# A three-layer tower on eight cores: new orders of its pieces on every engine, and six instead of twelve weight tiles decoded on GpSimd

## The chip, the cores and the metric

One Trainium2 chip, all 8 cores. The metric is the device time of the slowest core in microseconds, less is better. Each core computes two of the 16 images with the same program; the cores exchange nothing.

## The reference

Input `x` is (16, 192, 64, 2): 16 images, 192 tokens, 64 complex coefficients. Three layers follow one another on `h` (16, 192, 512).

```
# 1 token layer: a bank of 64 decaying complex exponentials per token
dtA = A * dt                       # A = -exp(inv_A_real) + 1j * A_imag
C   = B * x * (exp(dtA) - 1) / A
h   = 2 * real(sum_n C[n] * exp(dtA[n] * l)),  l = 0..511
# 2 gated delta rule on layernorm(h): 16 heads, key width 16, value width 32
q, k, v = silu(causal_conv4(x @ W)); q, k normalised per head
beta = 2 * sigmoid(..);  g = -exp(A_log) * softplus(..)
per token: S *= exp(g); delta = (v - k S) * beta; S += k delta; o = q S
h += (rmsnorm(o) * silu(gate)) @ o_w.T
# 3 feed-forward on layernorm(h), weights as 4-bit codes with a scale per 128 inputs
h += rmsnorm_rows((silu(x @ Wg) * (x @ Wu)) @ Wd)       # inner width 1408
```

## The kernel before

The 192 tokens are taken in three pieces of 64 (`NCH`); with two images a piece fills 128 partitions. All matmuls are float32. A piece `c` passes through these steps, each a function per engine:

- *token layer*: VectorE evaluates angles and powers (`widths`, `turns`, `angles`, `grown`, `weighted`, `params`) and doubles a table of exponentials in eight parts (`build(c, 0)` to `build(c, 7)`, lines 741 to 744); ScalarE gives sines (`sines`, `trig`), squares (`powers`) and side tables (`params`); TensorE multiplies the table (`tokens(c, half)`, line 1330: half 0 needs parts up to 5, half 1 up to 7), ScalarE evacuates (`evac`), VectorE transposes into rows (`rows_`) and takes layer norm statistics (`stats`, line 798), GpSimd the inverse root (`root`, line 1044), ScalarE normalises (`centred`, line 1133).
- *front of the delta rule*: TensorE transposes (`normalise`) and projects (`logits`, `project`, `opened` for the gate); ScalarE copies and applies the first tap (`taken`), VectorE convolves (`conv`, line 808); `keys`, `norms`, `widen`, `spread`, `decays`, `betas`, `expand`, `products`, `masked`, `relate` form the scaled keys, decays and the triangular system of each block of 16 tokens; `invert` inverts it on VectorE, `turned` (ScalarE, line 1238) and `factors` lay it out.
- *recurrence*: four steps `s` per piece, each a chain TensorE `recur`, VectorE `solve` (line 930), TensorE, ScalarE `recur` (line 1245), TensorE, VectorE `carry` (line 941); then `squares`, `output`, and the output projection `attend` (8 wide matmuls, then VectorE line 964).
- *feed-forward*: `lifted` and `second` normalise and transpose; `hidden(c, j)`, j = 0 to 5, is 32 matmuls (16 for j = 5), a SiLU on ScalarE (line 1276) and a product on VectorE (line 974); `down_first` (12 wide matmuls) and `down` (10) follow, then the final norm.
- *weights of the feed-forward*: 27 tiles in 9 loads `q` of 4, 4, 4, 4, 4, 4, 1, 1, 1. SP loads the codes into two buffers in turn (load q waits until load q - 2 is decoded), VectorE unpacks them (`unpack(q)`), and each tile is multiplied by its scales, on GpSimd (`codes`, line 1034) for the first `POOL_TILES[q]` tiles and on VectorE (`scale`, line 788) for the others. `hidden(0, j)` waits for the first `NEEDED[j]` loads.

Each engine runs its pieces in an order written out by hand: `dve_order`, `act_order`, `pe_order`, `pool_order`, `sp_order`. A piece waits for semaphores of other engines, and everything behind it on its engine waits with it. TensorE's waits for free PSUM banks are counted from these orders by `counted`, so they follow when an order changes.

In the orders before, `build(1, .)` is spread over recurrence 0 (four parts) and after it (four); `build(2, .)` stands whole after `down(0)`; `hidden(0, j)` is woven into the front of piece 1 on all engines, `hidden(1, j)` into the front and the recurrence of piece 2, and `hidden(2, j)` comes last, alone.

Of the kernel before, what the change touches and what calls it, by code (L numbers as in the profile page):

```python
# [24 lines left out]
NS = TC // SUB  # L25
# [37 lines left out]
POOL_TILES = [4, 4, 1, 1, 1, 1, 0, 0, 0]  # L63
# [3 lines left out]
WEIGHTS = 3  # L67


def program(nc, ins, out):  # L70
# [9 lines left out]
    with ctx:  # L80
# [115 lines left out]
        def dve_order(widths, turns, angles, inverse, grown, weighted, params, build, rows_, stats, unpack, scale, codes, conv, logits, rates_, expand,  # L196
# [50 lines left out]
            unpack(2)  # L247
            rates_(1)
            scale(2, 0, DVE_TILES[2])
            hidden(0, 0)  # L250
            conv(1, 0)
            masked(1)
            conv(1, 1)
            hidden(0, 1)
            expand(1)
            unpack(3)
            relate(1)
            hidden(0, 2)
            invert(1)
            scale(3, 0, DVE_TILES[3])  # L260
            hidden(0, 3)
            factors(1)
            hidden(0, 4)
            solve(1, 0)
            unpack(4)
            carry(1, 0)
            hidden(0, 5)
            solve(1, 1)
            scale(4, 0, 2)
            carry(1, 1)  # L270
            solve(1, 2)
            scale(4, 2, DVE_TILES[4])
            carry(1, 2)
            solve(1, 3)
            unpack(5)
            carry(1, 3)
            scale(5, 0, 1)
            squares(1)
            scale(5, 1, DVE_TILES[5])
            output(1)  # L280
            codes(6)
            codes(7)
            codes(8)
            angles(2)
            attend(1)
            down(0)
            params(2)
            for part in range(8):
                build(2, part)
            hidden(1, 0)  # L290
            rows_(2)
            stats(2, 0)
            hidden(1, 1)
            logits(2)
            rates_(2)
            conv(2, 0)
            masked(2)
            conv(2, 1)
            expand(2)
# [1233 lines left out]
```

## Time and profile before

| | us |
|---|---|
| median of 3 runs | 402.95 |
| all three | 405.06, 402.52, 402.95 |
| the profiled execution | 403.62 |
| its span on the slowest core (5) | 401.8 |
| spans of cores 0 to 3 | 399.7, 397.0, 397.5, 396.9 |
| spans of cores 4 to 7 | 400.6, 401.8, 400.7, 400.2 |
| mean granted TensorE clock of core 5 | 0.825 |

A profile is one execution; its durations are set against its own 403.62 us. Times in a timeline count from the first instruction of the span. PE is TensorE, DVE VectorE, ACT ScalarE, POOL GpSimd, SP the engine that issues the transfers. PEclk is the share of 2.4 GHz that TensorE was granted; 0.50 is 1.2 GHz. A timeline row merges equal instructions and gives the idle time before them and what ended it; "issue" means that nothing in the profile was waited for. A table by stage gives for each stretch its length and the busy time, with the number of instructions, of TensorE (matmuls), TensorE (weight loads), VectorE, ScalarE and GpSimd, in this order, then the granted clock, the busy share of the DMA engines and the GB/s that they moved.

### The profile page before, as it was taken

The page shows a single profiled execution, that of the slowest core. Times are in us where ns is not written, and L with a number is a line of the kernel's source. Part 1 is how long each engine was busy: PE and PEld are TensorE (multiplying, and loading weights), DVE is VectorE, ACT ScalarE, POOL GpSimd, SP SyncE. Part 2 cuts the span into 40 slices and gives each one's busy share as a digit, 9 for nine tenths or more (in the row PEclk, how much of TensorE's full clock was granted, in tenths as well). Part 3 has the DMA queues.
Part 4 walks back from the last instruction along what each step waited for, and adds up shares of the span by engine and source line. Part 5 has one row for each costly group of instructions (what it writes and reads, how often), then busy time and mean ns, then how long its engine had stood idle before and what let it go on. Part 6 is the DMA issues. An engine that isn't in the chain of part 4 may idle for free. (4 is left out here: it accounts for less than half of the span.)

```text
span 401.8 us, 8740 instructions; the slowest of 8 cores (396.9 to 401.8 us)
## 1 busy us (share of the span) xinstructions
PE 218.5 (54%) x3684; PEld 177.8 (44%) x3684; DVE 238.6 (59%) x616; ACT 107.0 (27%) x230; POOL 39.4 (10%) x65
## 2 busy tenths in 40 slices
PE   0001108860055629577777395538569077959992
PEld 0000007740044329457766232538549075428960
DVE  5899999985945957247864575974632912230100
ACT  3221105475002052452200305023661101212100
POOL 2600059200000021001010101001000000010000
PEclk9999999895555677968998589858959769997997
DMA  7970002400000000200020130100000000000000
GB/s 175 294 176 3 2 0 27 84 2 0 0 3 6 0 2 2 39 0 3 1 42 27 20 77 2 27 2 2 0 2 2 0 2 6 2 26 2 2 0 26
DMA packets 6968, 10.91 MB, mean 27 GB/s; under 512 B 2192, under 2 KB 3472, under 8 KB 6928
## 3 DMA queue, kind: packets, MB, share of 16 engines
q1 hardware_dynamic: 6928, 10.35, 11.2%
q8 instruction: 29, 0.48, 0.5%
q14 instruction: 11, 0.09, 0.1%
HBM read 9.55 MB, written 0.79 MB: 26 GB/s over the span
## 5 line engine op out<-in xcount | busy, mean ns | idle before, releaser
L1318 PE MATMUL ps<-x2T,wgu 128*128 128x128 f32 x528 | 74.3, 309 | 9.0 <-DVE wgu L788 3.4
L1318 PEld LDWEIGHTS ps<-x2T,wgu 128*128 128x128 f32 x528 | 72.0, 223 | 10.7 <-DVE wgu L788 3.6
L974 DVE TENSOR_TENSOR hid<-sg,ps 128x256 f32<-128x256 f32 (+1 forms) x18 | 7.2, 398 | 70.0 <-ACT sg L1276 70.0
L1330 PE MATMUL ps<-tab 128*32 128x32 f32 x384 | 5.8, 228 | 52.0 <-DVE tab L744 52.0
L1330 PEld LDWEIGHTS ps<-tab 128*32 128x32 f32 x384 | 5.1, 140 | 53.3 <-issue 37.3
L1318 PE MATMUL ps<-xT,wqkv 128*128 128x128 f32 x192 | 25.9, 304 | 0.0
L1318 PEld LDWEIGHTS ps<-xT,wqkv 128*128 128x128 f32 x192 | 25.5, 219 | 0.0
L1313 PE MATMUL ps<-consts,xn 128*128 128x128 f32 x24 | 5.8, 385 | 33.0 <-ACT xn L1133 22.7
L1066 ACT ACT_TABLE_LOAD x18 | 23.1, 1283 | 1.0 <-PEq L1479 0.7
L1276 ACT ACTIVATE sg<-ps 128x256 f32<-128x256 f32 (+1 forms) x18 | 6.5, 363 | 61.8 <-PE ps L1318 61.8
L808 DVE SCALAR_TENSOR_TENSOR cv<-cb,consts,cv 128x128 f32<-128x128 f32 x72 | 20.6, 349 | 3.5 <-ACT cv L1163 2.9
L1406 PE MATMUL ps<-arena 32*32 32x32 f32 x256 | 5.2, 222 | 28.9 <-DVE arena L930 24.6
L1460 PE MATMUL ps<-wdn,hid 128*128 128x512 f32 x36 | 18.1, 657 | 2.8 <-DVE wdn L788 2.8
L1313 PEld LDWEIGHTS ps<-consts,xn 128*128 128x128 f32 x24 | 3.7, 191 | 35.5 <-ACT xn L1133 23.4
L1034 POOL TENSOR_TENSOR wgu<-code,scales 128x704 f32<-128x704 fp8e4 x10 | 15.2, 1548 | 37.4 <-DVE code L781 37.4
L1126 ACT ACTIVATE ex<-ps,consts 128x256 f32<-128x256 f32 x12 | 6.9, 678 | 39.4 <-PE ps L1330 39.4
L1406 PEld LDWEIGHTS ps<-arena 32*32 32x32 f32 x256 | 4.0, 132 | 30.0 <-DVE arena L930 25.6
L1318 PE MATMUL ps<-wo,arena 128*128 128x512 f32 x24 | 13.6, 719 | 4.3 <-DVE arena L960 4.3
L1245 ACT ACTIVATE arena<-ps 128x128 f32<-128x128 f32 x12 | 3.3, 277 | 43.5 <-PE ps L1406 43.5
L1468 PE MATMUL ps<-wdn,hid 128*128 128x512 f32 x30 | 13.5, 599 | 0.8 <-issue 0.8
L1044 POOL TENSOR_SCALAR stat<-stat 128x1 f32<-128x1 f32 x6 | 1.3, 222 | 124.1 <-DVE stat L799 124.0
L1318 PE MATMUL ps<-xT,wg 128*128 128x128 f32 x96 | 13.4, 307 | 0.0
(210 smaller groups left out, 457.5 us busy)
## 6 DMA issues: line engine op xcount, KB each, us to landing
wqkv<-in_wqkv SPq DMA_DIRECT2D x1, 2048.0 KB, 13.8
code<-in_gup SPq DMA_DIRECT2D x8, 176.0 KB, 5.1
code<-in_dnp SPq DMA_DIRECT2D x5, 256.0 KB, 3.7
wg<-in_wg SPq DMA_DIRECT2D x1, 1024.0 KB, 21.1
wo<-in_wo SPq DMA_DIRECT2D x1, 1024.0 KB, 11.8
out<-htok SPq DMA_DIRECT2D x24, 32.0 KB, 1.7
scales<-in_gus SPq DMA_DIRECT2D x32, 22.0 KB, 5.0
wdn<-in_x SPq DMA_DIRECT2D x1, 384.0 KB, 6.4
```

Of the source, the lines that this page charges most:

```text
L808: i = dve.scalar_tensor_tensor(rows(cv[:, m, :]), cb[:, m, :, q:q + TC], taps[:, m, q:q + 1], rows(cv[:, m, :]), ALU.mult, ALU.add)
L974: dve.tensor_tensor(hid[:, m:m + w, :].rearrange("p m r -> p (m r)"), sg[:, n % 2, 0:w * P], ps[:, 4 + n % 2, 2 * P:(2 + w) * P], ALU.mult ...
L1034: pool.tensor_tensor(tile, value, scales[:, q % 2, 0:tile.shape[-1]], ALU.mult).then_inc(pool_decoded, 1)
L1066: act.preload_act_table_set(name)
L1126: i = act.activation(ex[:, :, h, q8].rearrange("p l q -> p q l"), ps[:, 0, :].rearrange("p (q l) -> p q l", l=NB)[:, q8, :], ACT.Copy, sca ...
L1276: act.activation(sg[:, n % 2, 0:w * P], ps[:, 4 + n % 2, 0:w * P], ACT.Silu, scale=FP8_SCALE).then_inc(f_sg, 1)
L1313: i = pe.transpose(dst[:, k * P:(k + 1) * P], src[:, k * P:(k + 1) * P], ident)
L1318: i = pe.matmul(dst, left(k), right(k), start=(k == 0), stop=(k == n - 1))
L1330: i = pe.matmul(ps[32 * s:32 * s + 32, 0, col:col + NB], e[:, 2:4].rearrange("p r e -> p (r e)"), e[:, 0:2].rearrange("p r e -> p (r e)"), ...
L1406: i = pe.matmul(ps[part, 7, P + DV * u:P + DV * u + DV], tri[c][part, NS * u + s, :], resid[part, u, :], start=True, stop=True)
L1460: pe.matmul(ps[:, 6, :], hid[:, k, :], wdn[:, k, :], start=(k == 0), stop=False)
L1468: i = pe.matmul(ps[:, 6, :], hid[:, k, :], wdn[:, k, :], start=False, stop=(k == KF - 1))
```

## The change

`POOL_TILES` takes all four tiles of load 0 and two of load 1 away from GpSimd. All four compute engines get a new order of the same pieces; each piece does what it did, with two waits that were implied by the old order now written out (`params` on VectorE waits for `expand` of the piece before, TensorE's `opened` for its inputs), `invert` closing with a wait for its own end, and `codes` on GpSimd taking a range of tiles. On VectorE the removed lines of the middle part are the same pieces at their old places; they are left out below.

```diff
-POOL_TILES = [4, 4, 1, 1, 1, 1, 0, 0, 0]
+POOL_TILES = [0, 2, 1, 1, 1, 1, 0, 0, 0]
@@ dve_order
             grown(0)
+            widths(1)
             weighted(0)
             params(0)
-            for part in range(8):
-                build(0, part)
+            build(0, 0)
...
+            build(0, 4)
+            inverse(1)
+            turns(1)
+            build(0, 5)
+            build(0, 6)
+            build(0, 7)
             unpack(0)
-            widths(1)
+            scale(0, 0, 2)
             rows_(0)
             stats(0, 0)
-            unpack(1)
-            inverse(1)
-            turns(1)
             grown(1)
+            weighted(1)
             logits(0)
-            weighted(1)
+            angles(1)
             rates_(0)
             conv(0, 0)
-            masked(0)
+            scale(0, 2, 4)
+            unpack(1)
+            scale(1, 0, 1)
             conv(0, 1)
-            angles(1)
             expand(0)
             params(1)
+            masked(0)
             relate(0)
...
             carry(0, 0)
+            scale(1, 1, 2)
             solve(0, 1)
             build(1, 1)
             carry(0, 1)
+            build(1, 2)
             solve(0, 2)
-            build(1, 2)
+            build(1, 3)
             carry(0, 2)
             solve(0, 3)
-            build(1, 3)
+            build(1, 4)
+            build(1, 5)
             carry(0, 3)
             squares(0)
             output(0)
-            for part in range(4, 8):
-                build(1, part)
+            build(1, 6)
+            build(1, 7)
+            unpack(2)
             attend(0)
             rows_(1)
             stats(1, 0)
+            scale(2, 0, 3)
+            unpack(3)
+            scale(3, 0, 2)
             logits(1)
+            scale(3, 2, 3)
+            unpack(4)
+            scale(4, 0, 1)
             rates_(1)
+            conv(1, 0)
+            scale(4, 1, 2)
+            angles(2)
+            conv(1, 1)
+            expand(1)
+            masked(1)
             hidden(0, 0)
+            relate(1)
+            invert(1)
             hidden(0, 1)
+            params(2)
+            factors(1)
+            solve(1, 0)
             hidden(0, 2)
+            scale(4, 2, 3)
+            unpack(5)
+            scale(5, 0, 2)
             hidden(0, 3)
+            build(2, 0)
+            build(2, 1)
             carry(1, 0)
+            scale(5, 2, 3)
             solve(1, 1)
+            build(2, 2)
             carry(1, 1)
             solve(1, 2)
+            unpack(6)
             carry(1, 2)
+            hidden(0, 4)
             solve(1, 3)
+            scale(6, 0, 1)
+            unpack(7)
             carry(1, 3)
             squares(1)
+            scale(7, 0, 1)
+            hidden(0, 5)
             output(1)
+            build(2, 3)
+            build(2, 4)
+            build(2, 5)
             attend(1)
+            build(2, 6)
+            build(2, 7)
+            unpack(8)
+            scale(8, 0, 1)
             rows_(2)
             stats(2, 0)
+            hidden(1, 0)
             hidden(1, 1)
+            down(0)
+            conv(2, 0)
+            conv(2, 1)
             logits(2)
             rates_(2)
...
-            hidden(1, 4)
...
-            hidden(1, 5)
...
             carry(2, 3)
+            hidden(1, 4)
+            hidden(1, 5)
             squares(2)
             output(2)
+            attend(2)
+            hidden(2, 0)
             down(1)
@@ pool_order
-            codes(0)
-            codes(1)
+            codes(1, 0, 1)
+            codes(1, 1, 2)
+            codes(2, 0, 1)
             root(0, 1)
             root(1, 0)
-            codes(2)
-            codes(3)
-            codes(4)
-            codes(5)
+            codes(3, 0, 1)
+            codes(4, 0, 1)
+            codes(5, 0, 1)
@@ act_order
+            trig(0)
             sines(0)
-            trig(0)
...
             taken(0, 0)
+            trig(1)
             widen(0)
+            keys(0)
+            taken(0, 1)
+            norms(0)
+            powers(1)
             decays(0)
+            opened(0)
+            params(1)
             expand(0)
             values(0)
...
+            trig(2)
             expand(1)
+            turned(1)
             values(1)
+            opened(1)
+            params(2)
             hidden(0, 2)
-            opened(1)
-            turned(1)
             hidden(0, 3)
+            recur(1, 0)
+            recur(1, 1)
             hidden(0, 4)
@@ pe_order
+            tokens(1, 0)
             attend(0)
-            tokens(1, 0)
             tokens(1, 1)
...
             project(1, 1)
+            opened(1)
+            norms(1)
             spread(1)
             hidden(0, 0)
-            norms(1)
             betas(1)
+            products(1)
             hidden(0, 1)
-            products(1)
             hidden(0, 2)
-            opened(1)
             hidden(0, 3)
+            recur(1, 0)
             hidden(0, 4)
-            recur(1, 0)
             hidden(0, 5)
...
+            attend(1)
+            tokens(2, 0)
             down_first(0)
-            attend(1)
+            second(1)
+            tokens(2, 1)
             down(0)
-            second(1)
             hidden(1, 0)
-            tokens(2, 0)
-            tokens(2, 1)
             hidden(1, 1)
             normalise(2)
-            logits(2)
             project(2, 0)
             project(2, 1)
+            logits(2)
+            hidden(1, 2)
+            norms(2)
+            opened(2)
+            betas(2)
             spread(2)
-            norms(2)
-            betas(2)
             products(2)
-            opened(2)
-            hidden(1, 2)
             hidden(1, 3)
+            hidden(1, 4)
+            hidden(1, 5)
             recur(2, 0)
...
@@ params of VectorE
+                dve.wait_ge(g_kb, 2 * c)
@@ invert
+                dve.wait_ge(k_inv, c + 1)
@@ codes of GpSimd
-            def codes(q):
+            def codes(q, first_, last_):
-                for tile, value in coded(q)[:POOL_TILES[q]]:
+                for tile, value in coded(q)[first_:last_]:
@@ opened of TensorE
+                pe.wait_ge(b_xT, 2 * (c + 1))
+                pe.wait_ge(weights_in, 16 * WEIGHTS)
```

## Rows read from the trace of the kernel before

**Rows 1.** The page, part 1: busy us (share of span) x instructions, by engine.

```profile
PE 218.5 (54%) x3684; PEld 177.8 (44%) x3684; DVE 238.6 (59%) x616; ACT 107.0 (27%) x230; POOL 39.4 (10%) x65
```

**Rows 2.** Busy table by stage, columns: us, length, busy us (instructions), PEclk, DMA, GB/s.

```profile
0.00:60.65 60.65, 2.16 (x128) 1.93 (x128) 52.32 (x147) 12.07 (x31) 15.10 (x36) 1.00 0.42 108
60.65:110.75 50.10, 22.48 (x282) 20.48 (x282) 42.40 (x116) 24.07 (x54) 12.08 (x8) 0.76 0.13 23
110.75:132.95 22.20, 11.36 (x608) 9.82 (x608) 12.89 (x30) 3.51 (x8) 0.00 (x0) 0.50 0.02 4
132.95:147.97 15.02, 8.86 (x140) 4.41 (x140) 12.57 (x20) 4.24 (x7) 2.09 (x6) 0.73 0.00 1
147.97:206.22 58.25, 42.37 (x442) 39.38 (x442) 35.63 (x98) 19.15 (x40) 3.06 (x2) 0.85 0.08 14
206.22:231.78 25.56, 14.24 (x627) 11.63 (x628) 12.25 (x31) 5.07 (x10) 2.30 (x2) 0.71 0.12 27
231.78:276.61 44.83, 27.82 (x225) 19.05 (x223) 32.94 (x65) 8.88 (x21) 2.65 (x7) 0.79 0.10 20
276.61:322.78 46.17, 27.54 (x346) 24.98 (x346) 25.20 (x85) 19.03 (x38) 0.00 (x0) 0.81 0.00 1
322.78:352.99 30.21, 25.57 (x678) 18.37 (x678) 6.59 (x19) 4.17 (x10) 0.00 (x0) 0.89 0.01 3
...
363.00:401.80 38.80, 31.24 (x198) 25.63 (x198) 3.30 (x8) 4.13 (x9) 0.55 (x1) 0.90 0.03 8
```

**Rows 3.** Timeline of POOL, columns: start us, duration us, engine, line, operation, [idle before].

```profile
59.30 0.23 POOL L1044 TENSOR_SCALAR stat<-stat 128x1 f32<-128x1 f32 x1
...
60.58 12.15 POOL L1034 TENSOR_TENSOR wgu<-code,scales 128x704 f32<-128x704 fp8e4 x8
```

**Rows 4.** Groups on DVE, 60.5 to 72.9 us: busy us, mean ns | idle before.

```profile
L679 DVE SCALAR_TENSOR_TENSOR wdn<-wdn 128x128 f32<-128x128 f32 x3 | 3.3, 1091 | 0.1
...
L698 DVE SCALAR_TENSOR_TENSOR wdn<-wdn 128x128 f32<-128x128 f32 x1 | 1.0, 976 | 0.0
```

**Rows 5.** Groups by form, whole span, DVE; the last from the page, part 5.

```profile
L744 DVE TENSOR_TENSOR tab<-ps,scr 128x512 f32<-128x512 f32 x12 | 8.3, 692 | 0.4
...
L788 DVE TENSOR_TENSOR wgu<-code,scales 128x704 f32<-128x704 fp8e4 x6 | 5.0, 885 | 0.0
...
L932 DVE TENSOR_TENSOR arena<-arena 128x128 f32<-128x128 f32 x12 | 3.4, 282 | 0.0
...
L1034 POOL TENSOR_TENSOR wgu<-code,scales 128x704 f32<-128x704 fp8e4 x10 | 15.2, 1548 | 37.4 <-DVE code L781 37.4
```

**Rows 6.** Timeline of DVE: four long waits, and the ends of params(2) to build(2).

```profile
94.57 0.27 DVE L719 TENSOR_TENSOR tab<-power,angle 128x64 f32<-128x64 f32 x1 [5.72 <-issue]
...
167.69 0.42 DVE L974 TENSOR_TENSOR hid<-sg,ps 128x256 f32<-128x256 f32 x1 [7.47 <-ACT sg L1276]
...
182.24 0.42 DVE L974 TENSOR_TENSOR hid<-sg,ps 128x256 f32<-128x256 f32 x1 [6.44 <-ACT sg L1276]
...
250.46 0.26 DVE L719 TENSOR_TENSOR tab<-power,angle 128x64 f32<-128x64 f32 x1
...
268.70 0.42 DVE L974 TENSOR_TENSOR hid<-sg,ps 128x256 f32<-128x256 f32 x1
...
308.72 0.42 DVE L974 TENSOR_TENSOR hid<-sg,ps 128x256 f32<-128x256 f32 x1 [10.44 <-ACT sg L1276]
```

**Rows 7.** Timeline of PE: two projections of 8 wide matmuls, a stall, hidden blocks.

```profile
133.01 6.30 PE L1318 MATMUL ps<-wo,arena 128*128 128x512 f32 x8 [4.33 <-DVE arena L960]
...
224.62 0.53 PE L1406 MATMUL ps<-arena 32*32 32x32 f32 x19 [3.43 <-issue]
...
269.73 6.25 PE L1318 MATMUL ps<-x2T,wgu 128*128 128x128 f32 x32
...
353.04 3.70 PE L1318 MATMUL ps<-wo,arena 128*128 128x512 f32 x8
...
363.00 21.79 PE L1318 MATMUL ps<-x2T,wgu 128*128 128x128 f32 x176 [0.69 <-ACT x2T L1267]
```

More of the change, by code:

```diff
@@ L278, in dve_order @@
             squares(1)
-            scale(5, 1, DVE_TILES[5])
+            scale(7, 0, 1)
+            hidden(0, 5)
             output(1)
[L281 to L284, printed above, removed]
+            build(2, 3)
+            build(2, 4)
+            build(2, 5)
             attend(1)
[L286 to L290, printed above, removed]
+            build(2, 6)
+            build(2, 7)
@@ L314, in dve_order @@
             carry(2, 3)
+            hidden(1, 4)
+            hidden(1, 5)
             squares(2)
             output(2)
+            attend(2)
+            hidden(2, 0)
             down(1)
-            attend(2)
-            for j in range(6):
-                hidden(2, j)
+            hidden(2, 1)
+            hidden(2, 2)
+            hidden(2, 3)
+            hidden(2, 4)
+            hidden(2, 5)
             down(2)
@@ L352, in act_order @@
             columns(0)
-            powers(1)
             gates(0)
             taken(0, 0)
+            trig(1)
             widen(0)
+            keys(0)
+            taken(0, 1)
+            norms(0)
+            powers(1)
             decays(0)
-            taken(0, 1)
-            keys(0)
-            norms(0)
+            opened(0)
+            params(1)
             expand(0)
             values(0)
-            opened(0)
-            trig(1)
-            params(1)
             turned(0)
-            for s in range(NS):
-                recur(0, s)
+            recur(0, 0)
+            recur(0, 1)
+            recur(0, 2)
+            recur(0, 3)
             output(0)
@@ L397, in act_order @@
             output(1)
-            trig(2)
+            evac(4)
             lifted(1)
+            evac(5)
+            second(1)
+            centred(2)
             down(0)
-            params(2)
-            second(1)
             hidden(1, 0)
-            evac(4)
-            evac(5)
-            centred(2)
             hidden(1, 1)
             columns(2)
+            taken(2, 0)
+            taken(2, 1)
+            keys(2)
+            hidden(1, 2)
             gates(2)
             widen(2)
-            taken(2, 0)
+            norms(2)
             decays(2)
-            taken(2, 1)
-            keys(2)
-            norms(2)
+            hidden(1, 3)
+            values(2)
+            hidden(1, 4)
             expand(2)
-            values(2)
+            turned(2)
             opened(2)
-            hidden(1, 2)
-            hidden(1, 3)
-            turned(2)
             recur(2, 0)
-            hidden(1, 4)
             recur(2, 1)
+            recur(2, 2)
             hidden(1, 5)
-            recur(2, 2)
             recur(2, 3)
             output(2)
-            down(1)
             lifted(2)
             second(2)
-            for j in range(6):
-                hidden(2, j)
+            hidden(2, 0)
+            down(1)
+            hidden(2, 1)
+            hidden(2, 2)
+            hidden(2, 3)
+            hidden(2, 4)
+            hidden(2, 5)
             down(2)
@@ L442, in pe_order @@
             project(0, 1)
-            spread(0)
             opened(0)
             norms(0)
+            spread(0)
             betas(0)
             products(0)
-            for s in range(NS):
-                recur(0, s)
+            recur(0, 0)
+            recur(0, 1)
+            recur(0, 2)
+            recur(0, 3)
+            tokens(1, 0)
             attend(0)
-            tokens(1, 0)
             tokens(1, 1)
@@ L895, in invert @@
                             i = dve.tensor_reduce(dst[:, g], pr[:, g], X, ALU.add)
-                            if size == 8 and dst is to:
+                            if size == 8 and last:
                                 i.then_inc(k_inv, 1)
```

63 lines of the change are left out of this document (23 added, 40 removed).

## The prediction

> **What bounds the kernel now.** I read the page first: no engine is full; TensorE and VectorE are each busy for little more than half of the span [rows 1]. So the kernel is bound by who waits for whom, and the span is best read as a chain of stages. The busy table by stage [rows 2] is cut at eleven milestones: layer norm of piece 0 begins (60.65), first `solve` (110.75), `output(0)` ends (132.95), layer norm of piece 1 begins (147.97), `solve(1, 0)` (206.22), `output(1)` ends (231.78), the transposes of `normalise(2)` (276.61), `solve(2, 0)` (322.78), `output(2)` ends (352.99), the last piece's hidden layer begins (363.00), end. The reader is to see three kinds of stage: VectorE alone works (the first, 52.3 of 60.65 us, and 231.78 to 276.61, 32.9 of 44.83); a recurrence, where four engines hand over small tiles (four short rows, TensorE at its low clock of 1.2 GHz, granted 0.50); and stages where both engines have much work and yet wait in turn (147.97 to 206.22: TensorE 42.4, VectorE 35.6 of 58.25). Only the last, 38.8, is filled by TensorE.
>
> Then the timelines say which waits are avoidable. VectorE stands idle 5.72, 7.47, 6.44 and 10.44 us at four places [rows 6]: its next instruction in program order needs a late result, and independent work lies behind it. Eight weight tiles on GpSimd [rows 3] fall on VectorE's busiest time.
>
> **The change, stage by stage.** Durations without a group are those that the same piece had in the timeline before. Nothing is computed differently; only six 128x704 decodes move from GpSimd (1.55 us each) to VectorE (0.885 us) [rows 5], 5.3 us more of VectorE. The price of leaving them on GpSimd: while its eight ran, VectorE operations between SBUF tiles took 1091 and 976 ns (first and last of seven groups [rows 4]) against 282 ns elsewhere for the 128x128 shape [rows 5]. The nine operations of the seven groups took 11.3 us where their shapes cost 2.4: 8.9 lost. Those that read or write PSUM lost nothing. The Trainium skill says the same (SBUF — State Buffer, "Who interferes with whom": a VectorE operation with two SBUF inputs and a GpSimd operation reading SBUF exclude each other); by that rule the six remaining tiles, too, block in every place where they meet such work. From the rows I charge that: 2.4 us for the two of piece 1, 1.5 and 1.15 for those of pieces 3 and 4, 1.15 for piece 5, none for piece 2's (it meets `attend`, which reads PSUM).
>
> *0 to layer norm 0: 60.65 becomes 56.8.* `stats(0, 0)` ended at 50.7, but its `root` on GpSimd began only at 59.30 [rows 3], behind `weights(1)`, which waits for the reciprocal of `inverse(1)`. Now `inverse(1)` and `turns(1)` (3.2 us) come before, and two decodes (1.7): 50.7 + 3.2 + 1.7 - 0.3 = 55.3; `root` 1.4.
>
> *To the first solve: 50.1 becomes 44.8.* Less 8.9 of blocking, less the 5.72 wait [rows 6] (`trig(1)` stood behind `expand`, `values` and `opened` on ScalarE and now stands near the front). Plus what moves in: two decodes 1.7, `unpack(1)` 2.1, one decode 0.9, 2.3 more of `grown(1)`, and blocking 2.4. ScalarE's `params(1)` now waits for `relate(0)` with `expand(0)` and `values(0)` queued behind it; `factors(0)` and `recur(0, 0)` wait for those, but the 7.2 us of `invert(0)` cover them (3.5 us of work). Without that cover it would cost 3.5.
>
> *Recurrence 0: 22.2 becomes 22.5.* Six build parts instead of four lie in its gaps, where VectorE waits for TensorE anyway; of the two before `carry(0, 3)` 0.3 shows at `squares(0)`. Without that cover two parts would cost 4.1.
>
> *Output 0 to layer norm 1: 15.0 becomes 13.0.* A build part is three operations of about 0.69 [rows 5]. With two left instead of four, the output projection is late next: 6.3 at the low clock [rows 7], then `tokens(1, 1)` 0.8, evacuation 1.3, `rows_` and `stats` 3.3, `root` 1.3.
>
> *To solve(1, 0): 58.25 becomes 44.5.* `hidden(0, 0)` no longer stands ahead of `conv(1, 0)` on VectorE (7.47), nor `hidden(0, 1)` ahead of `expand(1)` (6.44) [rows 6]. TensorE's 42.4 [rows 2] lose `hidden(0, 4)` (3.8 for 32 matmuls, from 176 in 21.79 [rows 7], rounded down from 4.0), 38.6 remain. I leave 5.9 idle: 4.1 because `hidden(0, 3)` needs VectorE's `hidden(0, 1)`, now behind the 7.2 us of `invert(1)`, and 1.8 for hand-overs. VectorE takes in `unpack(4)`, decodes, `angles(2)`, `params(2)` and blocking, 41.6 in all, so both engines are near full. It is the tightest stage.
>
> *Solve(1, 0) to output 1: 25.56 becomes 25.4.* `carry(1, 0)` now has 8.4 us of VectorE work ahead of it, two build parts among them; `recur(1, 1)` waits for it. TensorE fills that with `hidden(0, 4)` and `(0, 5)`, 5.7. So 9.7 for the first step, 6.2 for two, 8.1 from the last `solve` to the end of `output` as in piece 0, 1.4 for stalls of instruction issue (one took 3.43 here [rows 7], bounds 0 and 3.4).
>
> *To normalise(2): 44.83 becomes 27.8.* Before, 18.2 us of `params(2)` and `build(2)` (250.46 to 268.7 [rows 6]), 2.75 of `angles(2)` and most of `unpack`/`scale` 6 to 8 stood here on VectorE. Five build parts (10.3) remain. Now TensorE's queue is the limit: attend 6.3, tokens 1.9, `down_first` 6.5, transposes 0.7, `down` 4.6, two hidden pairs 7.6, 0.2.
>
> *To solve(2, 0): 46.17 becomes 39.1.* The 10.44 wait for `hidden(1, 2)` ahead of `relate(2)` goes [rows 6]. But `hidden(1, 2)` and `opened(2)` now lie on TensorE ahead of `betas(2)`: columns 1.5, projections 7.4, logits 1.1, hidden 4.5, norms 1.5, opened 4.5, betas and spread 2.1, decays and `gam` 1.3, masks and relate 4.0, invert and one hidden 7.7, factors 3.5.
>
> *Recurrence 2: 30.21 becomes 18.5.* `hidden(1, 4)`, `(1, 5)` and `down_first(1)` stood between its steps; of the 25.57 us of matmuls there [rows 2] some 13 were theirs. Three bare steps 10.4, then 8.1. *To the last hidden layer: 10.0 becomes 11.8*, as the rest of `down_first(1)` is late for `attend(2)`. *Tail: 38.8* in the same order (`down(1)` slips behind `hidden(2, 0)` where it finds room).
>
> Sum: 56.8 + 44.8 + 22.5 + 13.0 + 44.5 + 25.4 + 27.8 + 39.1 + 18.5 + 11.8 + 38.8 = 343.0. Such a sum sees no unplanned stall, so I add 3, about one issue stall like that of 3.43 [rows 7] (bounds: none, and three of them): span 346. The profiled execution took 403.62 for a span of 401.8, and the median was 402.95: the time is span plus 1.8, **348 us**, 14% faster.
>
> **Rivals.**
> *Low clock on the way of piece 2 (364).* Thirty-two matmuls took 6.25 us after an idle stretch [rows 7] and 4.0 in the tail. Some 208 of them stand on the path between `normalise(2)` and `solve(2, 0)`; 6.5 blocks x 2.4 = 16. For it: that stage ran at 0.81 granted. Against: the new queue ahead of it is dense.
> *Better (336).* No stall, VectorE's `hidden(0, 1)` not late, TensorE at 2.4 GHz throughout: 12 less.
> *Only the front gains (393).* If pieces 1 and 2 are bound by hand-overs that I misread, only 3.9 + 5.3 + 2.0 - 0.3 = 10.9 remain. Against: four idle rows name their cause.
> *Slower: the small matmuls keep the clock down (410).* With the builds gone from between, attend, `down_first` and the hidden pairs follow straight on a recurrence at 0.50. The output projection took 6.30 at 1.2 GHz and 3.70 at 2.4 [rows 7], a factor of 1.7. Some 180 us of matmul busy time lies after 132.95 [rows 2]. The 55 us of gain are gone when 79 of them fall to the low level (79 x 0.7 = 55); at 88, 410. Against: in each stage rich in matmuls the grant rose to 0.85 or more before. The Trainium skill (TensorE: Matmul & The Clock Gate, "What's actually happening") has activity release the throttle; by it the denser queue would sooner raise the grant than lower it, which I trust in part.
> *The change does nothing:* orders are what each engine executes, so this could be only if all waits were equal; 1%.
>
> **How the numbers follow.** Forecast case, 338 to 358: 0.60. Low clock in piece 2, 358 to 370: 0.17. Better, 332 to 338: 0.08. Front only, or anything from 370 to 399: 0.10. No change: 0.02. Slower: 0.03. The range 332 to 370 holds the first three, 0.85. One per cent is about what a measurement of this kernel can tell from no change: faster 0.95, same 0.02, slower 0.03.
>
> **What would show it.** Right: layer norm 0 on ScalarE at 57, the first `solve` (line 930 moved with the code) near 102, `solve(1, 0)` near 182, transposes of `normalise(2)` near 235, last hidden layer near 304; VectorE's waits of 7.47 and 10.44 gone; VectorE busy within 3 us of before. Wrong: VectorE idle over 5 us ahead of `hidden(0, 1)` or `params(2)`; TensorE idle over 10 us between `hidden(0, 2)` and `recur(1, 1)`, waiting for the state of `carry(1, 0)`; 32 hidden matmuls over 5 us in pieces 0 and 1; SBUF operations of VectorE over 1 us beside the GpSimd tiles of pieces 3 to 5.

## The result and the profile after

The changed kernel takes **345.17 us** (median of 4 runs, 344.32 to 345.49) against 403.81 of the kernel before (4 runs beside it, 402.52 to 405.06): ratio 0.8545, interval 0.8508 to 0.8581. The profiled execution took 345.44 for a span of 343.6. Repeated later on another chip it gave 345.16 (343.17 to 345.92). Some executions had a die at a lower clock and were longer: most of the last group of experiments below, there by up to 14 us, and two of the four of the kernel with hidden blocks between the steps of recurrence 2; of these kernels only the executions without it are given there, two each.

The page of the changed kernel, parts 1 and 2:

```profile
PE 208.4 (61%) x3684; PEld 169.6 (49%) x3684; DVE 237.9 (69%) x622; ACT 102.3 (30%) x228; POOL 34.4 (10%) x59
...
PEclk9999999996555556599969855999999955899997
```

VectorE is busy as long as before (237.9 against 238.6 [rows 1]) in a span 58 us shorter, GpSimd is busy 5.0 less. TensorE's busy time fell by 10 with the same 3684 matmuls, so part of them ran at a higher clock. The busy table by stage of the changed kernel, cut at the same eleven milestones as [rows 2]. Its columns: us, length, busy us (instructions) of PE, PEld, DVE, ACT and POOL, PEclk, DMA share, GB/s:

```profile
0.00:56.55 56.55, 2.17 (x128) 1.93 (x128) 49.09 (x139) 11.74 (x32) 15.03 (x35) 1.00 0.42 115
56.55:101.34 44.79, 21.07 (x282) 19.57 (x282) 42.50 (x128) 23.86 (x54) 3.74 (x2) 0.76 0.06 13
101.34:124.77 23.43, 12.66 (x672) 10.81 (x672) 17.71 (x37) 4.56 (x10) 0.00 (x0) 0.50 0.16 27
124.77:139.12 14.35, 8.36 (x76) 3.89 (x76) 13.16 (x21) 2.49 (x3) 4.75 (x7) 0.62 0.01 1
139.12:182.99 43.87, 37.51 (x410) 35.81 (x410) 38.98 (x113) 21.77 (x50) 3.88 (x2) 0.82 0.10 19
182.99:210.68 27.69, 15.44 (x656) 13.86 (x656) 21.05 (x45) 3.96 (x10) 1.66 (x1) 0.72 0.18 46
210.68:236.74 26.06, 24.95 (x227) 15.51 (x228) 17.16 (x28) 7.18 (x11) 2.63 (x6) 0.90 0.01 2
236.74:273.27 36.53, 29.91 (x396) 28.16 (x394) 25.93 (x86) 16.45 (x37) 0.55 (x1) 1.00 0.03 9
273.27:293.96 20.69, 15.10 (x613) 11.19 (x614) 6.58 (x19) 3.68 (x9) 0.00 (x0) 0.52 0.02 4
293.96:306.69 12.73, 11.87 (x30) 5.13 (x28) 1.57 (x4) 1.94 (x3) 1.05 (x3) 0.98 0.00 0
306.69:343.60 36.91, 29.36 (x198) 23.75 (x198) 4.20 (x10) 4.72 (x11) 1.09 (x2) 0.94 0.06 15
```

Set beside the prediction, in its order (the letters are used below):

| stage | before | predicted | after | after minus predicted |
|---|---|---|---|---|
| A, to layer norm 0 | 60.65 | 56.8 | 56.55 | -0.2 |
| B, to solve(0, 0) | 50.10 | 44.8 | 44.79 | 0.0 |
| C, recurrence 0 | 22.20 | 22.5 | 23.43 | +0.9 |
| D, to layer norm 1 | 15.02 | 13.0 | 14.35 | +1.4 |
| E, to solve(1, 0) | 58.25 | 44.5 | 43.87 | -0.6 |
| F, to the end of output(1) | 25.56 | 25.4 | 27.69 | +2.3 |
| G, to normalise(2) | 44.83 | 27.8 | 26.06 | -1.7 |
| H, to solve(2, 0) | 46.17 | 39.1 | 36.53 | -2.6 |
| I, to the end of output(2) | 30.21 | 18.5 | 20.69 | +2.2 |
| J, to the last hidden layer | 10.01 | 11.8 | 12.73 | +0.9 |
| K, tail | 38.80 | 38.8 | 36.91 | -1.9 |
| sum | 401.8 | 343.0 | 343.6 | +0.6 |

The gain lies where VectorE had waited ahead of independent work: E gave 14.4, G 18.8, H 9.6, I 9.5. The waits of 7.47, 6.44, 5.72 and 10.44 [rows 6] are gone: between layer norm 0 and the last piece's hidden layer the longest waits of VectorE are 6.96, for `attend(2)`, and 5.16. Timeline of TensorE, changed kernel, excerpts (start us, duration us, engine, line, operation, [idle before <- releaser]; L1359 is L1318 of before):

```profile
111.20 0.33 PE L1444 MATMUL ps<-arena 32*32 32x32 f32 x8 [1.95 <-issue]
...
124.83 6.55 PE L1359 MATMUL ps<-wo,arena 128*128 128x512 f32 x8 [2.87 <-DVE arena L1001]
...
175.71 6.71 PE L1359 MATMUL ps<-x2T,wgu 128*128 128x128 f32 x32 [3.49 <-DVE hid L1015]
...
195.49 0.21 PE L1465 MATMUL ps<-arena 32*32 32x32 f32 x1 [1.20 <-issue]
200.35 0.47 PE L1454 MATMUL ps<-arena 32*32 32x32 f32 x18 [1.57 <-issue]
203.84 0.53 PE L1449 MATMUL ps<-arena 32*32 32x32 f32 x20 [0.84 <-issue]
...
246.27 3.84 PE L1359 MATMUL ps<-x2T,wgu 128*128 128x128 f32 x32
...
277.45 0.43 PE L1444 MATMUL ps<-arena,tab 32*32 32x32 f32 x16 [1.19 <-issue]
284.88 0.26 PE L1465 MATMUL ps<-arena,tab 32*32 32x32 f32 x1 [0.49 <-issue]
288.38 0.48 PE L1454 MATMUL ps<-arena,tab 32*32 32x32 f32 x19 [0.20 <-issue]
289.70 7.75 PE L1503 MATMUL ps<-wdn,hid 128*128 128x512 f32 x12
...
306.69 19.92 PE L1359 MATMUL ps<-x2T,wgu 128*128 128x128 f32 x176 [0.69 <-ACT x2T L1308]
```

To be seen: the forecast idle time ahead of `hidden(0, 3)` (4.1 expected, 3.49 found), the stalls that no engine explains ("issue") inside the recurrences, and blocks of one shape at two speeds: 32 hidden matmuls in 3.84 with the granted clock at 1.00, and in 6.71 after the idle stretch, with a granted clock of 0.55 over that block.

Timeline of VectorE, changed kernel: `conv(0, 0)`, which met no GpSimd tile, then three places that met one, and the first `solve` of piece 1.

```profile
68.26 3.58 DVE L848 SCALAR_TENSOR_TENSOR cv<-cb,consts,cv 128x128 f32<-128x128 f32 x12
...
76.47 6.01 DVE L848 SCALAR_TENSOR_TENSOR cv<-cb,consts,cv 128x128 f32<-128x128 f32 x12
...
140.99 3.02 DVE L828 TENSOR_TENSOR wgu<-code,scales 128x704 f32<-128x704 fp8e4 x2
...
147.57 1.13 DVE L870 TENSOR_SCALAR arena<-arena 128x16 f32<-128x16 f32 x1
...
182.98 0.29 DVE L971 TENSOR_TENSOR arena<-ps,arena 128x128 f32<-128x128 f32 x1 [1.89 <-PE ps L1444]
```

Timeline of GpSimd, changed kernel: the two tiles of load 1, then the root of piece 1's layer norm (`root(1, 0)`, three operations; the expectation on it below counts it as the second, behind `root(0, 1)`).

```profile
75.71 3.74 POOL L1075 TENSOR_TENSOR wgu<-code,scales 128x704 f32<-128x704 fp8e4 x2 [19.20 <-DVE code L821]
...
136.74 0.69 POOL L1085 TENSOR_SCALAR stat<-stat 128x1 f32<-128x1 f32 x1 [2.21 <-DVE stat L839]
137.51 1.06 POOL L1087 TENSOR_TENSOR stat<-stat,consts 128x1 f32<-128x1 f32 x1
138.67 0.42 POOL L1089 TENSOR_SCALAR stat<-stat 128x1 f32<-128x1 f32 x1
```

`conv(0, 1)` (76.47) took 6.01 where `conv(0, 0)` took 3.58: 2.4, as charged. `root(1, 0)` took 2.35 from start to end, where I had reckoned with 1.3: the difference was not charged, and is taken up below.

### The profile page after: what moved, and what is told of

Read it like the earlier page. It is cut to its first block, busy times and chain, and to the rows that moved or that the text cites. A ratio compares the mean times of both kernels' runs of the same rounds, so it can differ in the third digit from the quotient of the medians.

```text
span 343.6 us, 8743 instructions; the slowest of 8 cores (338.8 to 343.6 us)
## 1 busy us (share of the span) xinstructions
PE 208.4 (61%) x3684; PEld 169.6 (49%) x3684; DVE 237.9 (69%) x622; ACT 102.3 (30%) x228; POOL 34.4 (10%) x59
## 4 chain that ended last, share of the span: by engine, by line
DVE 40%; PE 34%; issue 15%; ACT 6%; POOL 1%; DMA 1%; DVEq 0%; POOLq 0%; SPq 0%; ACTq 0%
PE ps L1359 19%; PE ps L1503 4%; DVE cv L848 4%; DVE tab L784 3%; DVE scr L932 2%; DVE scr L782 2%; DVE ps L781 2%; PE ps L1449 2%; PE ps L1454 2%; PE ps L1465 2%; DVE wgu L828 1%; PE ps L1511 1%; PE ps L1444 1%; PE ps L1464 1%; DMA wdn<-in_coef 1%
## 5 line engine op out<-in xcount | busy, mean ns | idle before, releaser
L1359 PE MATMUL ps<-x2T,wgu 128*128 128x128 f32 x528 | 64.3, 284 | 7.5 <-DVE hid L1015 4.9
L1359 PEld LDWEIGHTS ps<-x2T,wgu 128*128 128x128 f32 x528 | 62.7, 199 | 9.1 <-issue 7.7
L1371 PEld LDWEIGHTS ps<-tab 128*32 128x32 f32 x384 | 4.8, 132 | 49.4 <-issue 45.0
L1359 PE MATMUL ps<-xT,wqkv 128*128 128x128 f32 x192 | 26.4, 307 | 0.8 <-ACT xT L1183 0.8
L848 DVE SCALAR_TENSOR_TENSOR cv<-cb,consts,cv 128x128 f32<-128x128 f32 x72 | 23.3, 383 | 5.1 <-ACT cv L1204 4.7
L1359 PEld LDWEIGHTS ps<-xT,wqkv 128*128 128x128 f32 x192 | 25.9, 223 | 1.0 <-ACT xT L1183 1.0
L1359 PE MATMUL ps<-wo,arena 128*128 128x512 f32 x24 | 16.4, 846 | 7.3 <-DVE arena L1001 7.3
L1503 PE MATMUL ps<-wdn,hid 128*128 128x512 f32 x36 | 18.5, 668 | 0.0
L1075 POOL TENSOR_TENSOR wgu<-code,scales 128x704 f32<-128x704 fp8e4 x4 | 7.5, 1880 | 72.6 <-DVE code L821 72.6
L1359 PEld LDWEIGHTS ps<-wo,arena 128*128 128x128 f32 x24 | 6.4, 277 | 15.6 <-issue 8.1
L784 DVE TENSOR_TENSOR tab<-ps,scr 128x512 f32<-128x512 f32 (+1 forms) x18 | 11.8, 657 | 0.6
L782 DVE TENSOR_TENSOR scr<-tab,ps 128x512 f32<-128x512 f32 x18 | 12.2, 680 | 0.0
```

The costliest lines, as they stand in the source:

```text
L782: go(dve.tensor_tensor(m2, e[:, :, :, lo - m:lo], b, ALU.mult))
L784: return dve.tensor_tensor(e[:, :, :, lo + m:lo + 2 * m], m1, m2, ALU.subtract)
L848: i = dve.scalar_tensor_tensor(rows(cv[:, m, :]), cb[:, m, :, q:q + TC], taps[:, m, q:q + 1], rows(cv[:, m, :]), ALU.mult, ALU.add)
L1075: pool.tensor_tensor(tile, value, scales[:, q % 2, 0:tile.shape[-1]], ALU.mult).then_inc(pool_decoded, 1)
L1359: i = pe.matmul(dst, left(k), right(k), start=(k == 0), stop=(k == n - 1))
L1371: i = pe.matmul(ps[32 * s:32 * s + 32, 0, col:col + NB], e[:, 2:4].rearrange("p r e -> p (r e)"), e[:, 0:2].rearrange("p r e -> p (r e)"), ...
```

## The experiments

Two theories at the outset. One, that of the prediction: the gain is the waits taken out of VectorE's queue, piece by piece, and the tiles moved off GpSimd matter little. The rival: the tiles matter much, because their blocking sat on the path to the first `solve`, and the orders gain little without them. Eleven runs follow, of nine further kernels, the changed kernel again and one of the nine again, in three groups, each with the kernel before beside it. Only the second group has the changed kernel beside the others on the same chip.

**All tiles back on GpSimd, new orders.**

```diff
-POOL_TILES = [0, 2, 1, 1, 1, 1, 0, 0, 0]
+POOL_TILES = [4, 4, 1, 1, 1, 1, 0, 0, 0]
@@ dve_order
-            scale(0, 0, 2)
-            scale(0, 2, 4)
-            scale(1, 0, 1)
-            scale(1, 1, 2)
@@ pool_order
-            codes(1, 0, 1)
-            codes(1, 1, 2)
+            codes(0, 0, 4)
+            codes(1, 0, 4)
```

> The new orders, with GpSimd again decoding 12 tiles (all of loads 0 and 1). Theory (orders carry the gain, the tiles next to nothing): VectorE saves six decodes of 0.885 us = 5.3 and pays for blocking by eight tiles (8.9 before) in place of two (2.4 in the changed kernel, conv(0, 1) at 6.0 instead of 3.6): +1.2 us before the first solve, so 346 to 347, ratio 0.857 to the kernel before. Rival (the tiles are what counts): the front loses the 8.9 us again, 352 or more.

Measured 346.61 (346.05 to 347.22), 0.8575 of the kernel before. Layer norm 0 begins at 55.00 and the first `solve` at 103.50, against 56.55 and 101.34. In the mean of all eight cores the first `solve` comes at 103.45 and at 101.44. So with the new orders the moved tiles are worth 2 us at the first `solve` and some 1.4 in the time, the latter across two chips. Most of the gain is the orders'.

**Only the tiles, old orders** (the new constant and, in the old orders, `scale(0, 0, 4)` behind `unpack(0)` and `scale(1, 0, 2)` behind `unpack(1)`).

> The old orders, with six tiles only on GpSimd; the others follow their unpack on VectorE. Theory: 5.3 us of decodes come in ahead of the layer norm of piece 0, the blocking falls from 8.9 to some 2.2, so -1.4 us: 402. Rival: half of the gain of the front comes from the tiles alone, 396 or less.

Measured 404.01 (403.02 to 405.63), ratio 1.0022 with the interval 0.9993 to 1.0051: nothing, where I had expected a gain of 1.4. This expectation missed. Timeline of VectorE, then of GpSimd and ScalarE, in this kernel:

```profile
55.74 1.69 DVE L790 TENSOR_TENSOR wgu<-code,scales 128x704 f32<-128x704 fp8e4 x2
...
57.67 0.95 DVE L643 RECIPROCAL wdn<-wdn 128x128 f32<-128x128 f32 x1
```

```profile
58.71 0.46 POOL L1016 TENSOR_TENSOR wdn<-wdn 128x128 f32<-128x128 f32 x1 [41.44 <-DVE wdn L643]
```

```profile
65.30 0.81 ACT L1135 ACTIVATE xn<-htok,stat 128x512 f32<-128x512 f32 x1 [4.52 <-POOL stat L1050]
```

In the old order the decodes stand ahead of the reciprocal of piece 1, GpSimd's `weights(1)` waits for it, and `root(0, 0)` stands behind `weights(1)`: layer norm 0 comes at 65.30 instead of 60.65, 4.6 later. The stretch from there to the first `solve` (111.92) shrinks from 50.1 to 46.6, as two tiles block where eight did. One paid for the other, to 1.2 us at the first `solve`. By these rows the two parts of the change need each other at this spot, and the new place of `inverse(1)` makes the moved tiles affordable; no run moved `inverse(1)` alone.

**Only the front** (the new orders up to recurrence 0, the old ones from there) and **only the rest** (old orders and twelve tiles up to the first `solve`, the new ones from there).

> The new orders up to the first solve (line 930 of before) with the new tile split, the old orders behind it. Theory (stages add up): first solve at 101.3 instead of 110.75, all stages behind it as before, 394. Rival (the front's gain is given back at piece 1, where VectorE waits anyway): 400 or more.

> The old orders up to the first solve, with 12 tiles on GpSimd, and the new orders behind it. Theory (stages add up): 58.2 us of span gained in all, 9.4 of them in the front, so 48.8 here: 355. Rival (the stages hang together, the rest gains only because the front has worked ahead): 365 or more.

Front alone: 394.47 (393.15 to 396.09), ratio 0.9748, first `solve` at 101.04. Rest alone: 353.96 (353.11 to 354.12), ratio 0.8752, first `solve` at 110.96. Beside 403.36 of the kernel before in this group the two gain 8.9 and 49.4, together 58.3, and the whole change gained 403.81 - 345.17 = 58.6, on the next group's chip 401.35 - 345.16 = 56.2. Within these 2 us the two parts add up, as the prediction's sum assumed; that they meet the first figure to 0.3 is luck. The rival "only the front gains" falls: the front is 15%.

**The three build parts out of recurrence 1 again.**

```diff
             hidden(0, 3)
-            build(2, 0)
-            build(2, 1)
             carry(1, 0)
...
             solve(1, 1)
-            build(2, 2)
...
             output(1)
+            build(2, 0)
+            build(2, 1)
+            build(2, 2)
             build(2, 3)
```

> The changed kernel with build(2, 0) to build(2, 2) taken out of recurrence 1 and put behind output(1). Theory: inside recurrence 1 they were nearly free (TensorE has hidden(0, 4) and (0, 5) to do until 190.8 while VectorE's carry(1, 0) came at 191.5, so 0.7 comes back), while behind output(1) they make VectorE the bound: tokens(2, 0) stands ahead of down_first(0) in TensorE's queue and has to wait for 5.4 us more of VectorE. Net +4 to +5 us on the changed kernel: 349 to 350. Rival (they cost in the recurrence what they save behind it): within 1 us of the changed kernel, 344 to 346.

Measured 348.19 (346.56 to 348.84), 3.0 above the changed kernel beside it and some 1 to 2 below what I expected. Timeline of TensorE in this kernel:

```profile
204.93 5.84 PE L1359 MATMUL ps<-wo,arena 128*128 128x512 f32 x8 [4.42 <-DVE arena L1001]
216.44 1.08 PE L1371 MATMUL ps<-tab 128*32 128x32 f32 x64 [5.67 <-DVE tab L784]
217.45 6.42 PE L1503 MATMUL ps<-wdn,hid 128*128 128x512 f32 x12
```

From the first `solve` to the end of `output(1)` the recurrence takes 24.4, against 27.4 in the changed kernel of this group, 3.0 less. But then TensorE stands idle 5.67 for the tables, and `down_first` after it takes 6.42 where it takes 5.39 without the idle stretch. So the builds in `carry(1, 0)`'s way do cost the recurrence 3, and are still in the better place: without them there, `normalise(2)` comes at 236.5 against 235.4, and the first `solve` of piece 2, in the mean of the eight cores, at 273.6 against 270.3, about the 3.0 of the time. Where the other 2 us between these two milestones go was not traced.

**Hidden blocks between the steps of recurrence 2, as before the change.**

```diff
@@ pe_order
-            hidden(1, 4)
-            hidden(1, 5)
             recur(2, 0)
+            hidden(1, 4)
             recur(2, 1)
+            hidden(1, 5)
             recur(2, 2)
```

(with VectorE's and ScalarE's parts placed accordingly)

> The changed kernel with hidden(1, 4) and hidden(1, 5) put back between the steps of recurrence 2 on TensorE, ScalarE and VectorE, as in the kernel before. Theory (work on the chain costs its length): 5.7 us of matmuls enter the recurrence, the stage from solve(2, 0) to the end of output(2) grows from 20.7 to 25 or more; ahead of the recurrence nothing is won, VectorE's invert and factors are the bound there. +4 to +6 us: 349 to 351. Rival (they keep the clock up and pay for themselves): the granted clock of that stage rises from 0.52 to 0.8 or more, down_first(1) falls from 7.75 to 5.4 us and each step by some 0.7, so +1 or less: 346 at most.

Measured 346.92 and 349.58, in the mean 3.1 above, with a spread of 2.7 between them: a loss, but a little under the 4 to 6 that I expected. Timeline of VectorE, this kernel: the first and the last `solve` and the end of `output(2)`.

```profile
270.17 0.29 DVE L971 TENSOR_TENSOR arena<-ps,tab 128x128 f32<-128x128 f32 x1 [0.20 <-DVE tab L959]
...
288.98 0.29 DVE L971 TENSOR_TENSOR arena<-ps,tab 128x128 f32<-128x128 f32 x1 [0.74 <-PE ps L1444]
...
296.68 0.69 DVE L1001 TENSOR_TENSOR arena<-arena,gate 128x512 f32<-128x512 f32 x1
```

From the first `solve` to the end of `output` 27.2 here, 20.3 in the changed kernel of this group (272.11 to 292.45): 6.9 more. The first `solve` is 1.9 earlier, and the clock gives a little back: the granted clock of the stretch is 0.79 against 0.58, the last step took 2.82 against 3.97, and `down_first(1)` 6.51 against 7.20. So the large matmuls between the small ones did go with a higher clock, as the rival had it, yet cost more than they returned.

**A combined order**, from what the traces of the changed kernel showed: VectorE's `hidden(0, 1)` ahead of `invert(1)` (against the 3.49 idle), `params(2)` behind `solve(1, 0)`, one decode and no build ahead of `carry(1, 0)`, the other decodes and the builds spread over the later steps, and on TensorE `hidden(0, 4)` ahead of `recur(1, 0)`, and `down_first(0)` and the first two blocks of `hidden(1, .)` further ahead, with ScalarE's order to match. The main lines:

```diff
@@ dve_order
             relate(1)
-            invert(1)
             hidden(0, 1)
-            params(2)
+            invert(1)
+            hidden(0, 2)
             factors(1)
             solve(1, 0)
-            hidden(0, 2)
+            params(2)
+            hidden(0, 3)
             scale(4, 2, 3)
+            carry(1, 0)
+            solve(1, 1)
             unpack(5)
-            scale(5, 0, 2)
-            hidden(0, 3)
...
             build(2, 0)
-            build(2, 1)
-            carry(1, 0)
...
-            solve(1, 1)
-            build(2, 2)
...
             solve(1, 3)
...
+            build(2, 1)
...
             output(1)
+            build(2, 2)
@@ pe_order
-            recur(1, 0)
             hidden(0, 4)
+            recur(1, 0)
...
+            down_first(0)
             tokens(2, 0)
-            down_first(0)
             second(1)
+            hidden(1, 0)
             tokens(2, 1)
+            hidden(1, 1)
             down(0)
-            hidden(1, 0)
-            hidden(1, 1)
```

> An attempt at a better order in piece 1. Edits to the changed kernel: VectorE does hidden(0, 1) ahead of invert(1) and hidden(0, 2) right behind it, params(2) behind solve(1, 0), and only two build parts inside recurrence 1, not ahead of carry(1, 0); TensorE does hidden(0, 4) ahead of recur(1, 0), and down_first(0), hidden(1, 0) and hidden(1, 1) ahead of the pieces that wait for VectorE; ScalarE's order follows. Theory: TensorE no longer idles 3.49 us ahead of hidden(0, 3), which at the low clock took 6.7 us instead of 3.7, solve(1, 0) comes 1.7 earlier and recur(1, 1) 5.3 earlier; what moves behind output(1) lies beside TensorE's 26 us of matmuls. 340. Rival (the stage is bound by VectorE's work as a whole, which stays the same): 344 to 346. A mistake in my order (a piece late for TensorE behind output(1)) would show as 347 or more.

> The changed kernel itself once more, as the measure for the three others of this call: 345 us.

Measured **341.68** (340.65 to 342.57) against 345.16 (343.17 to 345.92) of the changed kernel on the same chip: 1.0% faster, the two ranges apart, and faster than both kernels of this case; I had expected 340. Timelines of this kernel, of TensorE and then of VectorE:

```profile
165.37 11.53 PE L1360 MATMUL ps<-x2T,wgu 128*128 128x128 f32 x96
178.51 3.81 PE L1360 MATMUL ps<-x2T,wgu 128*128 128x128 f32 x32 [1.61 <-DVE hid L1016]
182.25 0.45 PE L1445 MATMUL ps<-arena 32*32 32x32 f32 x32
```

```profile
182.88 0.29 DVE L972 TENSOR_TENSOR arena<-ps,arena 128x128 f32<-128x128 f32 x1 [1.47 <-PE ps L1445]
...
189.16 0.29 DVE L972 TENSOR_TENSOR arena<-ps,arena 128x128 f32<-128x128 f32 x1 [2.17 <-PE ps L1445]
```

The idle 3.49 is gone (96 hidden matmuls in one stretch of 11.53), but the first `solve` of piece 1 is no earlier (182.88; in the mean of the eight cores 181.4 against 181.3), since TensorE comes to `recur(1, 0)` only after `hidden(0, 4)`. What it wins is the step after: 6.3 from `solve(1, 0)` to `solve(1, 1)`, where the changed kernel of that group took 9.5 (182.31 to 191.78), and 23.4 instead of 27.4 to the end of `output(1)`. Several edits went in together, and no run took them apart.

**Two refinements.** `root(1, 0)` took 2.35 while VectorE decoded beside it. In the kernel with the new front alone VectorE stands idle beside it; its timeline of GpSimd:

```profile
136.97 0.21 POOL L1080 TENSOR_SCALAR stat<-stat 128x1 f32<-128x1 f32 x1 [2.41 <-DVE stat L834]
137.27 0.56 POOL L1082 TENSOR_TENSOR stat<-stat,consts 128x1 f32<-128x1 f32 x1
137.93 0.26 POOL L1084 TENSOR_SCALAR stat<-stat 128x1 f32<-128x1 f32 x1
```

Two kernels try the cause and TensorE's order in the combined one:

```diff
@@ dve_order, both kernels
             stats(1, 0)
-            scale(2, 0, 3)
             unpack(3)
+            scale(2, 0, 3)
@@ pe_order, second kernel, on top of the combined order
-            hidden(0, 4)
             recur(1, 0)
+            hidden(0, 4)
```

> The changed kernel with one edit: on VectorE unpack(3) (two operations with one tensor input, then one with two, 2.0 us) comes ahead of scale(2, 0, 3) (three 128x704 decodes with two SBUF inputs), so that other work runs beside the second root of piece 1 on GpSimd. Theory: the three 128x1 operations of that root took 2.35 us instead of the usual 1.3 because VectorE's decodes with two SBUF inputs ran beside them. Then they take 1.3 to 1.6 us here, the second layer norm of piece 1 begins about 1 us earlier, and the time falls by 0 to 1 us, 344.5. Rival: the root is slow there for a reason of its own (its place behind the output projection), or any VectorE work beside it does it: it still takes 2.3, and the time stays at 345.2.

> The combined order (341.7) with two edits: unpack(3) ahead of scale(2, 0, 3) as in x9_unpack_first, and on TensorE recur(1, 0) ahead of hidden(0, 4) again, as in the changed kernel. In the combined order TensorE reached recur(1, 0) at 182.3 us, after hidden(0, 4), which itself had waited 1.6 us for VectorE. If that order is what held solve(1, 0) at 182.9, it now comes near 179 to 180, output(1) ends 1 to 2 us earlier, and the time is 339.5 to 340.5. Rival: params(2) and hidden(0, 3), which lie between solve(1, 0) and carry(1, 0) on VectorE, take the gain back: the same 341.5 within 0.5.

> The combined order once more, on the chip of x9_unpack_first and x10_refined, as their measure: 341.7, within 1.

Two executions of each: 344.19 and 345.38 with `unpack(3)` first, 342.47 and 342.68 for the refined order, 340.05 and 341.63 for the combined one. The changed kernel did not run on this chip. Timeline of GpSimd of the first kernel, core 4:

```profile
133.36 0.38 POOL L1085 TENSOR_SCALAR stat<-stat 128x1 f32<-128x1 f32 x1 [1.05 <-DVE stat L839]
133.82 0.82 POOL L1087 TENSOR_TENSOR stat<-stat,consts 128x1 f32<-128x1 f32 x1
134.74 0.55 POOL L1089 TENSOR_SCALAR stat<-stat 128x1 f32<-128x1 f32 x1
```

The root takes 1.93: between the 1.22 with VectorE idle and the 2.35 beside decodes. So VectorE's work beside it is the cause, as I held, and its place is not (on all eight cores it took 1.93 here and 2.35 in the changed kernel); but I was wrong that the unpacking, two of whose three operations have one tensor input, would leave it alone. The root is 0.4 shorter, not the 0.75 or more that I expected, and the time cannot be told from the 345.2 of the changed kernel: theory and rival both missed in part.

The refined order is no better than the combined one, and by these few executions 1.7 worse. Timelines of TensorE and of VectorE in it, core 3:

```profile
175.01 0.45 PE L1445 MATMUL ps<-arena 32*32 32x32 f32 x32
180.09 0.65 PE L1450 MATMUL ps<-arena 32*32 32x32 f32 x32 [4.63 <-DVE arena L972]
...
182.64 7.22 PE L1360 MATMUL ps<-x2T,wgu 128*128 128x128 f32 x48
```

```profile
179.75 0.29 DVE L972 TENSOR_TENSOR arena<-ps,arena 128x128 f32<-128x128 f32 x1 [0.20 <-DVE arena L960]
190.39 0.29 DVE L972 TENSOR_TENSOR arena<-ps,arena 128x128 f32<-128x128 f32 x1 [6.53 <-PE ps L1445]
```

On the same core of the combined kernel beside it TensorE came to `recur(1, 0)` at 180.63, and the two `solve` lie at 181.26 and 189.54. So TensorE is there 5.6 earlier, and the first `solve` gains 1.5 on this core and 0.2 in the mean of all eight (180.41 against 180.65), since VectorE itself is not ready before. TensorE stands idle 4.63 for that `solve`, and only then come the 48 hidden matmuls that stand ahead of `recur(1, 1)`: they run from 182.64 to 189.86, at a granted clock of 0.77, and the second `solve` comes 2.4 later in the mean (191.03 against 188.63). The wait was moved, not removed, and grew.

## Why the prediction came out as it did

The 348 was 2.8 too high, the range held the time, and the mechanisms named for stages A, B and G are those that the traces show. Not every step was right, and the close sum hides it: the misses are +7.7 in C, D, F, I and J and -7.1 in A, E, G, H and K. That they cancel to 0.6 is luck.

*The stalls came, and more of them than the allowance of 3 us.* In F they took 3.6 (1.20, 1.57, 0.84), where 1.4 was charged; in I 1.9 (1.19, 0.49, 0.20), where nothing was; in C 4.3 (the longest 1.95), where the stage of before, whose length I took over, had 3.3 of them. These 5.1 us are most of what the three stages overran. Over the whole span such stalls took 12.6, against 9.5 before. And yet the sum without the allowance, 343.0, meets the span of 343.6, because I had put at nothing what pays for them.

*The term left out is the clock: I used durations of the kernel before for stages that are denser now.* The granted clock is 0.90 in G and 1.00 in H, where it was 0.79 and 0.81 [rows 2]; H has 29.91 of matmul time in 36.53. The 176 matmuls of the tail took 19.92 against 21.79 [rows 7]. I had priced 32 hidden matmuls at 4.5 in H; they took 3.84. Together G, H and K came out 6.2 below the sum. The rows put 4.4 of it down to large matmuls: `down_first(0)` 5.39 for 6.5, one hidden block and `opened(2)` in H 3.84 and 3.73 for 4.5 each, and the 176 of the tail. The rest was not traced, and no run changed the density of these stages alone: that packing raised the grant there is read from the rows, not tested. The rival "low clock on the way of piece 2" (364) fell in the sign. "The small matmuls keep the clock down" (410) fell as a whole, the mean granted clock of the slowest core being 0.829 for 0.825; in I it held, where the grant went from 0.89 to 0.52. What I had set against it was misread: G and H, with more matmul time than I, stood at 0.79 and 0.81 [rows 2], not at 0.85 or more. The Trainium skill (TensorE: Matmul & The Clock Gate, "What's actually happening") has activity release the throttle. The 1.00 of stage H agrees with it; the recurrences C and I, at 0.50 and 0.52 with TensorE busy for 12.66 of 23.43 and 15.10 of 20.69 us, show that the busy time of the table does not by itself tell the grant.

*D, 13.0 predicted, 14.35 found.* The step failed that took the root as 1.3: it took 2.35, slowed by the decodes that the change puts beside it, 1.1 of the 1.35. The output projection took 6.55 for 6.3. Every kernel with decodes beside this root shows 2.35, and the three in which VectorE stands idle beside it, the kernel before among them, 1.22. The prediction had charged the interference to VectorE alone.

*B, as charged.* 8.9 of blocking gone, 2.4 come back with the two tiles of load 1 of the weights (6.01 against 3.58); the prediction calls the loads pieces. The charge for load 3 (3.02 for two decodes that cost 1.77, so 1.25 against 1.5) and for load 5 (2.26 for a pair that costs 1.29 at pace, so 1.0 against 1.15) held as well; that for load 4 (1.13 for a 128x16 operation of 0.17, so 0.96 against 1.15) fell on one tiny operation. The tile of load 2 met `attend(0)` and cost nothing to be seen, as charged.

*E, 44.5 and 43.87.* TensorE waited 3.49 for VectorE's `hidden(0, 1)`, where 4.1 was charged, and the block after that wait took 6.71 instead of 3.8, a cost I had not set down; the rest of the stage made it good. On this core TensorE does end the stage, as reckoned: `solve(1, 0)` waits 1.89 for it. But VectorE is close behind. When the changed kernel ran again, `solve(1, 0)` waited for nothing but VectorE on four of the eight cores, the slowest among them, and in the refined order, where TensorE reaches `recur(1, 0)` at 175, on all eight; it came at 180.4 in their mean, against 181.3 in the changed kernel. So at most some 2 us of this stage hung on TensorE's wait. I had called both engines near full and then reckoned the stage by TensorE alone.

*F, I and J.* The build parts ahead of `carry(1, 0)` cost 3.0 (put back, the recurrence is that much shorter), and leaving the hidden blocks between the steps makes recurrence 2 6.9 longer and the time 3.1. In I three bare steps leave the clock at 0.52, and the `down_first(1)` behind them takes 7.75, where `down_first(2)` takes 5.32 in the tail; J, 0.9 over, begins with the rest of it.

The tiles, which the change's own description names, are its smallest part: some 1.4 of 58.6 with the new orders, nothing with the old ones.

## What to carry to other kernels

Where each engine runs a fixed order, look in its timeline for waits behind which independent work stands: new orders gave some 57 of 403 us here, though no engine was over 60% busy. A sum over milestones taken from the trace stayed close here because each stage named what is late next, and because its misses cancelled; price large matmuls by the clock that the new order will have, not the old one. And work moved between two engines is worth what the queue it enters leaves of it: the same six tiles gave 1.4 us or nothing, depending on what stood behind them.

## What was not expected of the hardware

- Interference between VectorE and GpSimd goes both ways, and reaches tiny operations. The root's three 128x1 operations took 0.21, 0.56 and 0.26 alone, 0.38, 0.82 and 0.55 beside VectorE's unpacking, and 0.69, 1.06 and 0.42 beside its decodes. The Trainium skill (SBUF — State Buffer, "Who interferes with whom") has a VectorE operation with two SBUF inputs contend with a GpSimd operation that reads SBUF; the row beside the decodes agrees. The GpSimd tiles, too, took 1.87 each (3.74 for two) beside `conv(0, 1)`, and 1.55 before [rows 5]. On VectorE an operation with one SBUF input lost time as well: the 128x16 TENSOR_SCALAR took 1.13 beside a tile, and 0.17 elsewhere.
- TensorE stalled for no reason that the profile names, 0.2 to 1.95 us at a time, ten times inside the recurrences and twice outside (1.05 and 1.78). What causes it stays open; no run was made on it.
- An idle stretch can cost twice: 32 hidden matmuls took 6.71 after 3.49 idle (granted clock 0.55), 3.81 after 1.61 idle (1.00) and 3.84 in a dense stretch (1.00), and twelve `down_first` matmuls 6.42 after 5.67 idle and a short block (0.84), and 5.39 without (1.00).
